# Two modulation rows and the last query block moved later, four rows moved ahead of a chunk of x

**Profiler page.** How to read it: one execution, slowest core, us unless ns; L and a number is a source line. 1 busy time by engine, 2 the same in 40 slices (tenths; PEclk the granted TensorE clock), 3 DMA queues, 4 the chain that set the end, 5 groups by cost and what they waited for, 6 DMA issues and landing times.

```text
span 628.0 us, 9750 instructions; the slowest of 8 cores (617.5 to 628.0 us)
## 1 busy us (share of the span) xinstructions
PE 563.4 (90%) x3758; PEld 388.0 (62%) x3758; DVE 438.5 (70%) x885; ACT 266.4 (42%) x506; POOL 302.8 (48%) x169
## 2 busy tenths in 40 slices
PE   2577899977799987999999999999998999989996
PEld 2466797956777763464545564555544557868885
DVE  4899795505468867688787787878859937475343
ACT  1416534540220033565655555555665333362200
POOL 0248739433267315556674756667577641720000
PEclk8569999997789986999999999999999999879999
DMA  8998738464348602261615334251034519500010
GB/s 246 343 291 292 233 84 180 125 157 119 73 151 177 155 35 89 81 135 43 139 57 115 89 77 128 55 121 64 34 136 168 154 36 299 176 9 1 35 67 34
DMA packets 78314, 78.53 MB, mean 125 GB/s; under 512 B 55434, under 2 KB 59930, under 8 KB 77340
## 3 DMA queue, kind: packets, MB, share of 16 engines
q1 hardware_dynamic: 78268, 77.91, 44.0%
HBM read 66.81 MB, written 9.97 MB: 122 GB/s over the span
## 4 chain that ended last, share of the span: by engine, by line
PE 60%; DVE 14%; DMA 10%; POOL 6%; ACT 4%; issue 3%; SPq 2%; ACTq 0%; DVEq 0%; POOLq 0%
PE ps L1637 11%; PE ps L1607 10%; PE ps L1654 9%; PE ps L1806 9%; PE ps L1577 9%; PE ps L1668 5%; DMA stage_g<-in_wT 3%; POOL hT L817 3%; DMA stage_e<-in_wmodT 2%; PE ps L1590 2%; DVE maxp L1310 2%; DMA xa<-in_x 2%; PE ps L1692 1%; DVE swp L1225 1%; POOL w L939 1%
## 5 line engine op out<-in xcount | busy, mean ns | idle before, releaser
L1100 ACT ACTIVATE probs<-ps 128x512 f32<-128x512 f32 (+1 forms) x320 | 155.4, 535 | 127.3 <-PE ps L1637 80.8
L923 POOL TENSOR_TENSOR probs<-probs,probs 128x1920 f32<-128x1920 f32 (+3 forms) x64 | 157.4, 2470 | 91.1 <-PE ps L1654 57.3
L1310 DVE TENSOR_REDUCE maxp<-ps 128x1 f32<-128x512 f32 x192 | 126.4, 683 | 43.4 <-PE ps L1607 43.4
L1607 PE MATMUL ps<-kst,qst 96*128 96x512 f32 (+3 forms) x320 | 113.7, 400 | 13.8 <-DVE maxp L1310 7.0
L1637 PE MATMUL ps<-qst,kst 98*128 98x512 f32 (+1 forms) x320 | 120.3, 410 | 3.5 <-ACT probs L1100 2.8
L1637 PEld LDWEIGHTS ps<-qst,kst 98*128 98x128 f32 x320 | 59.6, 193 | 50.1 <-ACT probs L1100 25.3
L1307 DVE CUSTOM_DVE_ANT_0 ps<-ps,mask_wide 128x128 f32<-128x128 f32 (+3 forms) x128 | 62.5, 494 | 21.0 <-PE ps L1607 20.0
L1607 PEld LDWEIGHTS ps<-kst,qst 96*128 96x128 f32 x320 | 60.8, 197 | 25.7 <-DVE maxp L1310 10.2
L1654 PE MATMUL ps<-probs,v 128*32 128x512 f32 (+15 forms) x1024 | 75.6, 399 | 0.0
L817 POOL TENSOR_TENSOR hT<-hf,hT 128x512 fp32r<-128x512 f32 x32 | 49.5, 1557 | 42.4 <-ACT hT L971 42.1
L1577 PE MATMUL ps<-hT_own,wq 128*128 128x512 f32 x192 | 54.0, 423 | 8.5 <-POOL hT_own L834 7.9
(11 more groups left out here) (133 smaller groups left out, 650.4 us busy)
## 6 DMA issues: line engine op xcount, KB each, us to landing
stage_l<-in_wmodT SPq DMA_DIRECT2D x25, 512.0 KB, 4.2
stage<-in_wmodT SPq DMA_DIRECT2D x16, 512.0 KB, 18.9
kst<-k_scratch SPq DMA_DIRECT2D x21, 256.0 KB, 5.3
qst<-q_scratch SPq DMA_DIRECT2D x21, 256.0 KB, 5.6
xa<-in_x SPq DMA_DIRECT2D x4, 1024.0 KB, 9.1
k_scratch<-qhl SPq DMA_DIRECT2D x8, 512.0 KB, 6.3
stage_q<-in_wq SPq DMA_DIRECT2D x4, 1024.0 KB, 9.0
stage_g<-in_wo SPq DMA_DIRECT2D x8, 512.0 KB, 5.7
```

The source lines that it names most:

```text
L923: nc.gpsimd.tensor_tensor(both, both, probs[second % PB][:, 2 * j + 1:NT, :, :], ALU.add).then_inc(pair_added, 1)
L1100: nc.scalar.activation(probs[tile % PB][:, u0:u1, :, :].rearrange("p u h r -> p (u h r)"), ps[:, EXP_BANK[n], 0:(u1 - u0) * P], ACT.Exp, s ...
L1310: nc.vector.tensor_reduce(found, round_scores, AX.X, ALU.max).then_inc(max_taken, 1)
L1607: ins = nc.tensor.matmul(s_max[:, r % RING_BUFS, 0:(t1 - t0) * P], qst[i][0:3 * D, u, :], kst[i][0:3 * D, t0 * P:t1 * P], start=True, stop ...
```

**Timings so far.**

- time, median of 3: 632.04 us (629.4 to 634.65)
- profiled execution, its time: 629.83 us
- its span, slowest core (core 1): 628.0 us
- TensorE matmul busy: 563.4 us (90%)
- DVE busy: 438.5 us (70%)
- GpSimd busy: 302.8 us (48%)
- ScalarE busy: 266.4 us (42%)
- chain that ended last: PE 60%, DVE 14%, DMA 10%, POOL 6%, ACT 4%
- spans of the 8 cores: 617.5 to 628.0 us

**Task.**

```python
mod = (_silu(L0_c) @ L0_wmod).reshape(L0_c.shape[0], 6, 1, -1)
sa, ca, ga, sb, cb, gb = (mod[:, 0], mod[:, 1], mod[:, 2], mod[:, 3], mod[:, 4], mod[:, 5])
ga = (2 * (ga >= 0) - 1) * jnp.maximum(jnp.abs(ga), 0.25)
gb = (2 * (gb >= 0) - 1) * jnp.maximum(jnp.abs(gb), 0.25)
h = _layernorm(x, axis=-1) * (1 + ca) + sa
x = x + ga * _L0_attn_ref(h, L0_attn_Wq, L0_attn_Wk, L0_attn_Wv, L0_attn_Wo)
h = _layernorm(x, axis=-1) * (1 + cb) + sb
x = x + gb * _L0_ffn_ref(h, L0_ffn_W, L0_ffn_b, L0_ffn_A, L0_ffn_B, L0_ffn_gate_w, L0_ffn_gate_b)
```

**Modification.** Four rows of the lead (pairs three and four, rows 4 to 7) are loaded and reduced ahead of x and the statistics of the second chunk, and the order of the turns gives chunk 0 one more turn before each turn of chunk 1. Two of the seven early rows become late rows, at step 30 of group 0 and at step 28 of group 6. The last query block is rotated on DVE at step 14 instead of 9, its high part is made at step 18 instead of 12, and its low part after the second instead of the first pair.

```diff
-EARLY_SLOT = (0, 1, 2, 0, 2, 2, 2)
+EARLY_SLOT = (0, 1, 2, 0, 2)
-LATE_STEPS = [()] + [(1, 19, 32)] * 5 + [(1, 19)] + [(1, 4, 7, 10, 13, 16, 19, 22)]
+LATE_STEPS = [(30,)] + [(1, 19, 32)] * 5 + [(1, 19, 28)] + [(1, 4, 7, 10, 13, 16, 19, 22)]
...
-TURNS = [(0, 0), (0, 1), (0, 2), (0, 3), (1, 0), (0, 4), (1, 1), (0, 5), (1, 2), (0, 6), (1, 3), (0, 7), (1, 4), (1, 5), (1, 6), (1, 7)]
+TURNS = [(0, 0), (0, 1), (0, 2), (0, 3), (0, 4), (1, 0), (0, 5), (1, 1), (0, 6), (1, 2), (0, 7), (1, 3), (1, 4), (1, 5), (1, 6), (1, 7)]
...
-LAST_Q_TURNED, LAST_Q_HIGH = 9, 12
+LAST_Q_TURNED, LAST_Q_HIGH, LAST_Q_LOW = 14, 18, 1
...
                 load_lead(2)
                 load_lead(3)
+                for j in range(4, 8):
+                    load_lead(j)
                 for half in range(2):
                     load_x(1, half)
-                for j in range(4, 10):
+                for j in range(8, 10):
                     load_lead(j)
...
                 load_early(4)
                 store_keys(2)
-                load_early(5)
-                load_early(6)
...
-                    if (n, k) == (0, 2):
+                    if (n, k) == (0, 4):
                         root(1)
...
-                        if g == 0 and j == 0:
+                        if g == 0 and j == LAST_Q_LOW:
                             low_rot(NROT - 1)
...
-                modulation(2)
-                modulation(3)
+                for j in range(2, 8):
+                    modulation(j)
                 sums_of(1, 0)
                 variance(1)
-                modulation(4)
-                modulation(5)
+                modulation(8)
+                modulation(9)
                 norm(1)
-                for j in range(6, LEAD):
+                for j in range(10, LEAD):
                     modulation(j)
...
                 for n, k in TURNS[:seq(0, KB - 1) + 1]:
-                    if n == 1:
-                        lead_parts(k + PART_LAG)
                     turn(n, k)
-                    if n == 0 and PART_LAG <= k < 2 * PART_LAG:
+                    if n == 0 and k >= PART_LAG:
                         lead_parts(k - PART_LAG)
                 for k in range(KB - PART_LAG, KB):
-                    turn(1, k - PART_LAG)
+                    turn(*TURNS[seq(0, KB - 1) + 1 + k - (KB - PART_LAG)])
                     lead_parts(k)
                 for n in range(1, CHUNKS):
                     for k in range(KB):
-                        if KB - PART_LAG + k < KB and n == 1:
-                            turn(1, KB - PART_LAG + k)
+                        if n == 1 and seq(0, KB - 1) + 1 + PART_LAG + k <= LAST_TURN[1]:
+                            turn(*TURNS[seq(0, KB - 1) + 1 + PART_LAG + k])
```

**Predicted.** It took a chain from engine to engine, not TensorE's rate, to bound the kernel. Terms: 5.9 + 2 + 2 - 1 = 9 us, taken as 8.5, giving 623.5 us, range 617 to 630.5.

**Effect.** Change in run time: -0.78%.

The changed kernel takes 627.11 us (median of 20 executions), the kernel before 634.43 us (20 executions beside them). The ratio is 0.9922, with a 95% interval of 0.9893 to 0.995: 0.8% faster, about 4.9 us of the 632 us, and clear of the measurement. Forecast was 623.5 us against 632.04 us, a ratio of 0.9865. The ratios leave out executions that ran longer because the cores of one die were granted a lower clock, which is why 0.9922 is not the quotient of the two medians; all means over cores in this text use cores with a mean granted clock of 0.94 or more.

A forecast was written before the change was run, and what follows sets the result against it.

The forecast's parts named there:

- The chain in the first stage: First stage: two modulation rows delay GpSimd's query copy and the key rotation; moving them ends the stage 5.9 us sooner.
- The lead's own gain: At the start, chunk zero's last low part has one turn of chunk one fewer before it: 2 us estimated.
- between two additions: Last query block's product on DVE, five steps later, falls between two GpSimd additions: 3 us less, 2 counted.
- I count 1 us: Inside the attention, the two moved rows cost DVE 1.2 us each, counted as 1 us of lost time.
- The way to the other side: First group, step 30: late row arrives some 8 us late, x of chunk one also delays DVE; time 635 us.

**Why the prediction was right about the direction and wrong about the size.**

**The main cause.** The kernel became 0.8% faster because the first stage ends about 5 us sooner: the first matmul of the row maxima came at 167.3 and 165.5 us in two kernels with the old first stage, and at 161.3 us in the mean of five with the new one. It became no faster than that because the attention took more than half of it back: the two modulation rows that were moved there made the end of group 0 0.8 to 1.2 us longer and group 6 1.8 us longer, about 2.7 us, against 1.2 us won around the last query block. With the two rows put back alone the kernel took 625.97 us (ratio 0.9913, interval 0.9864 to 0.9962), not distinguishable from the whole change (0.9922): with the other two parts in place, the 2.9 us that moving them won in the first stage (row maxima at 164.2 and 161.3 us) they cost in the attention.

**The chain in the first stage: right, but its size was the largest error.** The prediction said that two rows hold back the copy of a core's own queries and the rotation of the keys, and that the stage would end 5.9 us sooner by that and 2 us sooner by the lead's order (four of the first modulation rows ahead of the second chunk of x), together 7.9 us; it was 5.1. The step that failed is that the two gains were added. The idle 7.93 us of TensorE before the first query block did vanish. With the rows moved and the lead as before, the row maxima began at 161.9 us, 4.5 us sooner than the 166.4 us of the old stage; with the lead changed and the rows left, at 164.2 us, 2.2 us sooner; with both, at 161.3 us, 5.1 us sooner. The 2.2 us rest on one trace, whose cores spread from 160.6 to 168.3 us, so they are known to about 1 us; the mean over the eight cores says much the same, 621.3 us with only the last block later and 619.4 us with the new lead as well, on two chips. The terms were read on the slowest core, where the wait of TensorE was 7.9 us; over the 8 cores it ranged from 1.2 to 7.9 us. And they were added although they overlap: with the new lead the wait for the first row is 11.4 us in the mean over the cores, 14.1 us before and 13.0 us in the kernel with the last block alone. The lead wins part of the same wait that moving the rows removes. Why that load lands sooner with the new lead was not tried: its issue comes only 0.5 to 1.7 us sooner in the means (122.8 us, against 123.3 and 124.5 us in the two traces with the old lead).

**The lead's own gain: half a microsecond.** The forecast was 2 us at the last low part of chunk zero. In the traces before and after, chunk 0 is rotated at 66.7 and 66.2 us; the other kernels with the new lead have 65.2 to 66.0 us, those with the old one 66.2 and 66.4 us. That is 0.5 to 1 us. One turn less ahead of the last one of chunk 0 was paid with chunk 1, which is rotated at 83.6 us before and 84.6 us after.

**The last query block "between two additions": the step that failed in its reasoning.** The block was rotated at step 14 and not 9, so that one product of it would fall between two of GpSimd's additions; that was to save 2 us. In the kernel before there was room between them (239.7 to 245.7 us on core 1), since the long product itself held the steps up. In the changed kernel steps 9 to 14 have no stall any more, so step 14 comes when GpSimd goes from the first addition to the second with 0.5 us between them (233.3 to 233.8 us), and the product starts inside the second. It took 3.45 us on every core, where it had taken 4.10 us on every core; with the block back at step 9 it took 4.10 us again, and at step 17, at the end of the addition, 0.8 us. The place was read off the old timeline; the change itself moved the timeline. Of the 5.1 us that were to be had between the ninth and the 21st step's exponential (19.6 to 14.5 us) it won 1.2 us, and not by the waits that it was made for: TensorE's idle time in that stretch was 3.7 us before and 4.5 us after, while its 78 matmuls took 15.9 and 14.0 us, at a mean granted clock of 0.73 and 0.81. With the block at step 17 the idle time was 1.9 us and the matmuls took 12.6 us at 0.90. The prediction had no term for the clock.

The Trainium skill's page "SBUF — State Buffer", section "Who interferes with whom", states that a DVE instruction with two inputs in SBUF, the on-chip memory, contends with a GpSimd instruction that reads SBUF, and that the second one to issue is blocked until the first is done. The traces agree: the product of two tiles in that memory ends 0.55 us behind the addition in both kernels, and the product just ahead of it, which has one input there and takes 0.67 us, was not held up inside the addition.

**"I count 1 us" for the moved rows: it was 2.7 us.** The prediction took DVE's 1.2 us each for nearly free and had no wait for GpSimd in it. With the two reductions cut to 32 columns the kernel took 623.31 us and the end of group 0 returned from 9.6 to 8.5 us, but group 6 only from 33.6 to 32.7 us, since even a reduction of 32 columns took 2.29 us: it waited for GpSimd's addition. With the same row at step 9 instead of 28, group 6 took 31.8 us, as without it, and the kernel 624.74 us (ratio 0.9876, interval 0.9791 to 0.996). So the cost of 1.8 us is neither DVE's load nor the transfer: it is the place, inside an addition of GpSimd and just ahead of the last row maxima and the shift that the next group's scores wait for. Which of the two it needs, or whether both, was not tried.

**The way to the other side: real, but small here.** The prediction named as its way to a slower kernel that the row of group 0's step 30, loaded only after the last query block is stored, arrives 8 us late. It waited 0 to 1.6 us. The dependence exists: with the last query block at step 17 the wait was 0.8 to 4.2 us, and on the three cores where it was over 3 us more was lost than the removed collision had given (37.3 to 38.3 us from the ninth exponential to the end of group 0, 36.3 in the mean of the changed kernel).

**The sum.** With the measured terms, in one line: 5.1 (first stage) + 1.2 (last block) - 0.9 (end of group 0, 8.4 to 9.3 us in the mean of after, the last block back and the row at step 9) - 1.8 (group 6) = 3.6 us, where 5.9 + 2 + 2 - 1 = 9 was written. The timed ratio gives 4.9 us, interval 3.2 to 6.8 us, so the terms fit it. They are means over the cores, and the mean span of the eight cores fell by 2.2 us (622.0 to 619.8 us, executions with every core at a granted clock of 0.94 or more), 1.4 us less than the terms give. The ratio is of the slowest core. The spread between the cores at the row maxima shrank (160.8 to 170.9 us before, 160.4 to 163.3 us after), but over the whole kernel it did not: in the executions just named the slowest core stood 4.4 us above the mean before and 5.0 us after. What the ratio has above the 2.2 us stays open.

**What to carry to other kernels.**

An instruction that is moved to an engine with idle time costs what its new place costs: look for what runs beside it there (here GpSimd's additions) and what waits right behind it (here the shift of the next group). The same 1.2 us reduction cost 1.8 us at step 28 and nothing at step 9. Two cures for one wait aren't added: take the wait once. A place read off the old timeline holds only if the change doesn't move that timeline. And read a wait of one core beside the other seven before it is made a term.

**What the runs showed of the hardware that I had not expected.**

The collision between DVE and GpSimd doesn't scale with the DVE instruction: the reduction over 32 columns took 2.29 us and that over 1024 columns 3.32 us at the same step, and the first ended with the addition, the second 1.1 us behind it, which is about its own work. Reductions that read the matmuls' banks kept their 0.69 us throughout. This wait is not in the idle time of DVE's rows: the profile counts it as busy time of the instruction, so a row whose duration is above that of its fellows (3.32 beside 1.22 us) is where to look.
